# Quantized FFN on VectorE: the rounding offset taken off in the activations instead of by column sums, with another start and another last tile

**Trace summary.** How to read it: one execution, slowest core, us unless ns; L and a number is a source line. 1 busy time by engine, 2 the same in 40 slices (tenths; PEclk the granted TensorE clock), 3 DMA queues, 4 the chain that set the end, 5 groups by cost and what they waited for, 6 DMA issues and landing times.

```text
span 1386.7 us, 19890 instructions; the slowest of 8 cores (1379.2 to 1386.7 us)
## 1 busy us (share of the span) xinstructions
PE 1294.9 (93%) x6212; PEld 577.2 (42%) x6212; DVE 1024.3 (74%) x1510; ACT 783.8 (57%) x1122; POOL 132.9 (10%) x232
## 2 busy tenths in 40 slices
PE   2889999999986899999999999999999999999994
PEld 1344444444432344444444444444444444444441
DVE  4864776667672678888888788887888788887881
ACT  4578778985851655445554555545554555545530
POOL 3130022101111000001000010000000010000000
PEclk9999999999998999999999999999999999999997
DMA  9899299945848255546764466556867466434625
GB/s 293 252 298 311 77 283 307 275 138 158 237 122 190 80 108 116 98 92 120 127 123 93 101 123 137 101 92 113 120 137 94 93 124 142 88 62 77 88 44 91
DMA packets 253400, 198.49 MB, mean 143 GB/s; under 512 B 211824, under 2 KB 220016, under 8 KB 253040
## 3 DMA queue, kind: packets, MB, share of 16 engines
q0 software_dynamic: 32384, 118.51, 31.8%
q1 hardware_dynamic: 220912, 78.71, 30.0%
HBM read 105.96 MB, written 41.94 MB: 107 GB/s over the span
## 4 chain that ended last, share of the span: by engine, by line
PE 60%; DVE 4%; DMA 2%; ACT 1%; DVEq 1%; issue 1%; SPq 1%; POOL 0%; ACTq 0%; POOLq 0%
PE pp L849 30%; PE p L870 29%; PE pp L845 1%; DMA bl<-ln2b 1%; DVE u L743 1%; DVE ta L745 1%; DVEq L726 1%; DMA atl<-at_scr 1%; ACT qx L811 1%; SPq L693 1%; DVE u L724 0%; DVE outf L766 0%; ACT h L794 0%; DVE outf L768 0%; DVE ta L739 0%
## 5 line engine op out<-in xcount | busy, mean ns | idle before, releaser
L849 PE MATMUL pp<-w1t,xf 128*128 128x512 fp8e4 x2048 | 457.7, 382 | 0.0
L870 PE MATMUL p<-w2f,qx2f 128*128 128x512 fp8e4 x1984 | 435.3, 380 | 4.7 <-DMA qx2f<-qx 4.7
L619 PE MATMUL pa<-xrf,wqt 128*128 128x512 bf16 x1536 | 344.5, 385 | 6.8 <-ACT xrf L500 2.8
L811 ACT ACTIVATE qx<-u,cst,st_s 128x1024 f16<-128x1024 f32 x128 | 148.4, 1230 | 273.8 <-DVEq L751 273.8
L849 PEld LDWEIGHTS pp<-w1t,xf 128*128 128x128 bf16 x2048 | 196.3, 98 | 244.7 <-issue 20.7
L870 PEld LDWEIGHTS p<-w2f,qx2f 128*128 128x128 f16 x1984 | 194.5, 98 | 240.6 <-issue 7.9
L619 PEld LDWEIGHTS pa<-xrf,wqt 128*128 128x128 bf16 x1536 | 150.9, 99 | 187.8 <-issue 18.8
L794 ACT ACTIVATE h<-pp,st_d 128x1024 bf16<-128x1024 f32 x128 | 142.5, 1114 | 130.5 <-PE pp L849 130.5
L724 DVE SCALAR_TENSOR_TENSOR u<-h,ta,g 128x4096 f32<-128x4096 bf16 x32 | 143.3, 4478 | 4.0 <-ACT qx L811 4.0
L803 ACT ACTIVATE sqj<-h 128x1024 bf16<-128x1024 bf16 x128 | 135.3, 1057 | 19.2 <-ACT h L794 0.9
L743 DVE SCALAR_TENSOR_TENSOR u<-u,ta,bl 128x4096 f32<-128x4096 f32 x32 | 143.5, 4485 | 2.7 <-issue 0.4
(11 more groups left out here) (120 smaller groups left out, 884.8 us busy)
## 6 DMA issues: line engine op xcount, KB each, us to landing
wst<-w POOLq DMA_DIRECT2D x44, 512.0 KB, 6.7
xb<-x SPq DMA_DIRECT2D x36, 512.0 KB, 7.9
w2f<-w POOLq DMA_DIRECT2D x32, 512.0 KB, 11.3
out<-xb POOLq DMA_DIRECT2D x32, 512.0 KB, 7.9
out<-outf POOLq DMA_DIRECT2D x32, 512.0 KB, 6.6
xb<-x POOLq DMA_DIRECT2D x28, 512.0 KB, 8.7
at_scr<-atb SPq DMA_DIRECT2D x16, 512.0 KB, 5.9
u<-w POOLq DMA_DIRECT2D x14, 512.0 KB, 7.3
```

The source lines that it names most:

```text
L619: mm = t.matmul(PS[3 * (s % 2) + q][:, :], WQT[:, 3 * j + q, c, :], XRF[:, i % 2, c, :], start=(c == 0), stop=(c == 7))
L811: sc.activation(QX2[:, 1024 * c:1024 * (c + 1)], U2[:, 1024 * c:1024 * (c + 1)], ACT.Identity, bias=CST[:, 2:3], scale=ST_S2[:, r:r + 1]). ...
L849: mm = t.matmul(o[h], XF1[:, r, k, :], W1T[:, k, 1024 * c + 512 * h:1024 * c + 512 * (h + 1)], start=False, stop=(k == 7))
L870: mm = t.matmul(P[:, 512 * h:512 * (h + 1)], QX2F[:, r, k, :], W2T[:, k, 512 * h:512 * (h + 1)], start=(k == 0), stop=(k == 31))
```

**Timings so far.**

| what | us |
|---|---|
| median of the runs | 1388.15 |
| the profiled execution, time / span of its slowest core (5) | 1388.25 / 1386.7 |
| spans of the 8 cores | 1379.2 to 1386.7 |
| PE / DVE / ACT busy | 1294.9 / 1024.3 / 783.8 |
| idle of PE before L870, by the DMA qx2f<-qx | 4.7 |
| first matmul of `second(0)` / of `second(29)` starts | 496.95 / 1323.09 |
| landing of the two constant loads g<-ln2g, bl<-ln2b at the start of stage B | 12.3, 17.7 |

**Reference program.**

```
xn  = layernorm(x)
out = x + attn(xn) + ffn(xn)
attn: rmsnorm, one 1024x3072 product, q * scan(sigmoid(a), kv) over the tokens
ffn:  h = layernorm(xn); h = bitlinear(h, w1, b1)      # 1024 -> 4096
      h = gelu(h); h = layernorm(h); h = bitlinear(h, w2, b2)   # 4096 -> 1024
bitlinear(x, w, b): x rounded to -127..127 by its row's maximum,
                    w rounded to -1, 0, 1 by its mean; product, scaled back, + b
```

**Change tried.** VectorE no longer waits for the norm constants G2 and BL2 at the start of stage B, but in `ln2(0)`. TensorE's `column_sums()` and VectorE's `offset()` are gone. ScalarE's rounding goes to `QX2O` (fp16), and VectorE takes 1536 off it into `QX2` (bf16) in four passes (`quant2`), which the transposes then read. `finish` is one operation instead of two. `ATL` has two buffers. In the last tile `ln2` does its first pass in four parts, `second` works on one half of the columns after the other, and `finish_last` adds the attention to x in `XB` ahead, then the product's halves, and each half is stored plainly by SyncE and by ScalarE; x of that tile is no longer stored by GpSimd.

```diff
 @blkB.vector
-                v.wait_ge(s_g2l, 32)
                 def ln2(n):
...
+                    if n == 0:
+                        v.wait_ge(s_g2l, 32)
+                    parts = 4 if n == NTL - 1 else 1
+                    for c in range(parts):
+                        e = slice(H // parts * c, H // parts * (c + 1))
+                        if n >= 1:
+                            v.wait_ge(s_r2, 4 * (n - 1) + (c + 1 if n == NTL - 1 else 4))
+                        v.scalar_tensor_tensor(U2[:, e], H1[:, r, e], TA[:, 2:3], G2[:, e],
+                                               A.subtract, A.mult).then_inc(s_h1f, 1)
+                    if n == NTL - 1:
+                        quant2(n - 1)
...
+                def quant2(n):
+                    for c in range(4):
+                        v.wait_ge(s_r2, 4 * n + c + 1)
+                        if n >= 1:
+                            v.wait_ge(s_qt[c], 16 * n)
+                        v.tensor_scalar(QX2[:, 1024 * c:1024 * (c + 1)], QX2O[:, 1024 * c:1024 * (c + 1)],
+                                        -HALF, None, A.add).then_inc(s_q2, 1)
...
                 def finish(n):
...
-                    v.tensor_tensor(OUTF[:, r, :], P[:, :], CS[:, :], A.add).then_inc(s_p2, 1)
-                    v.drain()
-                    v.scalar_tensor_tensor(OUTF[:, r, :], OUTF[:, r, :], ST_D2[:, n % 4:n % 4 + 1], ATL[:, :],
+                    v.scalar_tensor_tensor(OUTF[:, r, :], P[:, :], ST_D2[:, n % 4:n % 4 + 1], ATL[:, r, :],
                                            A.mult, A.add).then_inc(s_of, 1)
+                def finish_last():
+                    n = NTL - 1
+                    x_ready(v, n)
+                    v.wait_ge(s_atl[1], 16 * 16)
+                    v.tensor_tensor(XB[:, 3, :], XB[:, 3, :], ATL[:, 1, :], A.add).then_inc(s_xa, 1)
+                    v.drain()
+                    for h in range(2):
...
+                        v.scalar_tensor_tensor(XB[:, 3, c], P2[:, c], ST_D2[:, n % 4:n % 4 + 1], XB[:, 3, c],
+                                               A.mult, A.add).then_inc(s_of, 1)
                 ln1_scales(v, 2)
                 ln1_quant(v, 2)
-                offset()
                 for n in range(NTL - 2):
                     ln2(n)
                     if n >= 1:
                         finish(n - 1)
+                    quant2(n)
                     if n + 3 < NTL:
                         ln1_scales(v, n + 3)
                 ln2(NTL - 2)
                 ln2(NTL - 1)
                 finish(NTL - 3)
+                quant2(NTL - 1)
                 finish(NTL - 2)
-                finish(NTL - 1)
+                finish_last()
 @blkB.scalar
...
-                    sc.activation(QX2[:, 1024 * c:1024 * (c + 1)], U2[:, 1024 * c:1024 * (c + 1)], ACT.Identity,
+                    sc.activation(QX2O[:, 1024 * c:1024 * (c + 1)], U2[:, 1024 * c:1024 * (c + 1)], ACT.Identity,
                                   bias=CST[:, 2:3], scale=ST_S2[:, r:r + 1]).then_inc(s_r2, 1)
...
+                sc.wait_ge(s_of, NTL + 1)
+                sc.dma_start(rows(out_h, NTL - 1)[:, 512:1024], XB[:, 3, 512:1024]).then_inc(s_last, 16)
 @blkB.tensor
...
+                    if n == NTL - 1:
+                        for h in range(2):
+                            for c in range(4):
+                                if h == 0:
+                                    t.wait_ge(s_qt[c], 16 * (n + 1))
+                                for k in range(8 * c, 8 * (c + 1)):
+                                    mm = t.matmul(P2[:, 512 * h:512 * (h + 1)], QX2F[:, r, k, :],
+                                                  W2T[:, k, 512 * h:512 * (h + 1)],
+                                                  start=(k == 0), stop=(k == 31))
+                            mm.then_inc((s_mh, s_m2)[h], 1)
+                        return
...
-                column_sums()
                 first(0)
                 first(1)
```

More of the change, by code:

```diff
@@ L137, in build_program @@
         s_r2 = SEM("s_r2")
-        s_cs = SEM("s_cs")
-        s_csm = SEM("s_csm")
-        s_p2 = SEM("s_p2")
+        s_q2 = SEM("s_q2")
         s_qt = [SEM(f"s_qt{c}") for c in range(4)]
@@ L143, in build_program @@
         s_of = SEM("s_of")
-        s_atl = SEM("s_atl")
+        s_atl = [SEM("s_atl0"), SEM("s_atl1")]
+        s_xa = SEM("s_xa")
+        s_mh = SEM("s_mh")
+        s_last = SEM("s_last")
         s_xo = [SEM(f"s_xo{r}") for r in range(4)]
@@ L159, in build_program @@
         CST = SB("cst", [128, 3], F32)
-        ONB = SB("onb", [128, 128], BF16)
         SW = SB("sw", [128, 4], F32)
@@ L352, in _ @@
                 v.memset(CST[:, 2:3], HALF)
-                v.memset(ONB[:, :], 1.0)
                 v.memset(ONES[:, :], 1.0)
@@ L629, in build_program @@
             U2 = S("u2", [128, H], F32)
-            CS = S("cs", [128, D], F32)
             SQJ = S("sqj", [128, 2, D], BF16)
@@ L633, in build_program @@
             BL2 = S("bl2", [128, H], BF16)
-            QX2 = S("qx2", [128, H], FP16)
-            QX2F = S("qx2f", [128, 2, 32, 128], FP16)
-            ATL = S("atl", [128, D], BF16)
+            QX2O = S("qx2o", [128, H], FP16)
+            QX2 = S("qx2", [128, H], BF16)
+            QX2F = S("qx2f", [128, 2, 32, 128], BF16)
+            ATL = S("atl", [128, 2, D], BF16)
             OUTF = S("outf", [128, 2, D], F32)
@@ L670, in _ @@
                     store_x(n)
-                for n in range(NTL + 1):
+                for n in range(NTL):
                     if n + 6 < NTL:
@@ L675, in _ @@
                         accumulate(n - 1)
-                    if n + 6 < NTL:
+                    if n + 6 < NTL - 1:
                         store_x(n + 6)
                 for r in range(2):
-                    g.wait_ge(s_acc[r], 16 * 16)
+                    g.wait_ge(s_acc[r], 16 * (16 - r))
             @blkB.sync
@@ L683, in load_at @@
                 def load_at(n):
-                    if n >= 1:
-                        sync.wait_ge(s_of, n)
-                    sync.dma_start_transpose(ATL[:, :], at_h[:, 128 * n:128 * (n + 1)]).then_inc(s_atl, 16)
+                    if n >= 2:
+                        sync.wait_ge(s_of, n - 1)
+                    sync.dma_start_transpose(ATL[:, n % 2, :], at_h[:, 128 * n:128 * (n + 1)]).then_inc(s_atl[n % 2], 16)
                 def sp_qx2(n):
                     for c in range(4):
-                        sync.wait_ge(s_r2, 4 * n + c + 1)
+                        sync.wait_ge(s_q2, 4 * n + c + 1)
                         if n >= 2:
@@ L697, in _ @@
                 load_at(0)
+                load_at(1)
                 sp_xf(sync, 2)
@@ L700, in _ @@
                     sp_qx2(n)
-                    if 1 <= n < NTL - 2:
-                        load_at(n)
+                    if n >= 1 and n + 1 < NTL:
+                        load_at(n + 1)
                     if n + 3 < NTL:
                         sp_xf(sync, n + 3)
-                load_at(NTL - 2)
-                load_at(NTL - 1)
+                sync.wait_ge(s_of, NTL)
+                sync.dma_start(rows(out_h, NTL - 1)[:, 0:512], XB[:, 3, 0:512]).then_inc(s_last, 16)
                 for r in range(2):
-                    sync.wait_ge(s_acc[r], 16 * 16)
+                    sync.wait_ge(s_acc[r], 16 * (16 - r))
+                sync.wait_ge(s_last, 32)
             @blkB.vector
             def _(v):
-                v.wait_ge(s_g2l, 32)
                 def ln2(n):
@@ L751, in ln2 @@
                     v.drain().then_inc(s_vsc, 1)
-                def offset():
-                    v.wait_ge(s_csm, 1)
-                    v.tensor_scalar(CS[:, :], P2[:, :], -HALF, None, A.mult).then_inc(s_cs, 1)
-                    v.drain()
+                def quant2(n):
[5 more added lines that the diff above has]
+                                        -HALF, None, A.add).then_inc(s_q2, 1)
                 def finish(n):
@@ L761, in finish @@
                     v.wait_ge(s_m2, n + 1)
-                    v.wait_ge(s_atl, 16 * (n + 1))
+                    v.wait_ge(s_atl[r], 16 * (n // 2 + 1))
                     if n >= 2:
@@ L765, in finish @@
                     P = PP[0] if n == NTL - 2 else P2
-                    v.tensor_tensor(OUTF[:, r, :], P[:, :], CS[:, :], A.add).then_inc(s_p2, 1)
-                    v.drain()
-                    v.scalar_tensor_tensor(OUTF[:, r, :], OUTF[:, r, :], ST_D2[:, n % 4:n % 4 + 1], ATL[:, :],
-                                           A.mult, A.add).then_inc(s_of, 1)
+                    v.scalar_tensor_tensor(OUTF[:, r, :], P[:, :], ST_D2[:, n % 4:n % 4 + 1], ATL[:, r, :],
[5 more added lines that the diff above has]
+                    v.tensor_tensor(XB[:, 3, :], XB[:, 3, :], ATL[:, 1, :], A.add).then_inc(s_xa, 1)
+                    v.drain()
+                    for h in range(2):
+                        if h == 0:
+                            v.wait_ge(s_mh, 1)
+                        else:
```

(21 more changed lines are left out.)

**Predicted.** TensorE was taken to bound stage B's steady part at 28.49 us per tile; start 18 plus tail 7.5 minus middle 1, about 25 us off, gave 1363 us, range 1356 to 1371.

**Outcome.** The edit saved 1.3% of the run time.

The changed kernel takes 1370.26 us (median of 4 runs, 1369.51 to 1370.8) beside 1388.45 us for the kernel before in the same comparison; the ratio is 0.9869, with a 95% interval of 0.9855 to 0.9882. It is faster by 18.2 us; the forecast was 1363 us, 1356 to 1371. The profiled execution's slowest core is now core 0, with a span of 1368.3 us; the other cores have 1360.0 to 1367.8. In some executions of any of these kernels the cores of one die show a lower granted clock and take some per cent longer; the times and ratios given here leave these out.

The account below looks back on a forecast made before the run.

Parts of the forecast that it names:

- the start of the second stage: Start of stage B: without column sums (16 us) and VectorE's wait for norm constants (18.8 us), 18 us come off.
- VectorE's loop: Middle, per tile: `ln1_scales` to scale 23.2 us, rounding 4.64 and last pass make 28.3 to 28.6 us, level with TensorE's 28.49.
- the two-byte pass: Last pass of `quant2` in VectorE's loop: put at 0.4 us, where the pass reading four bytes takes 0.69.
- the middle: Stage B's 30 tiles: `quant2` waiting for ScalarE's four roundings should cost 0 to 3 us and only eat slack.
- The feared case: Middle: offset pass takes 1.2 us and waits, loop some 29.5 us, total about 1394 us; chance of slower 0.03.
- The tail: End of kernel: two buffers, one half-width operation after the product, plain stores and a four-part first pass take 7 to 8 us off.

**Why the prediction was right, and which term was off.**

**The main cause of the measured outcome is the start of the second stage.** The kernel before did two things side by side there: TensorE summed the columns of a weight for 16 us, and VectorE stood still until two norm constants had landed, to about 442 us. With both gone the first product of the second layer starts 19.8 us earlier on core 0 (477.02 for 496.85) and 15 us earlier on core 4. Counted from the stage's own first instruction it is 17.5 us on core 0 and 16.4 on average over the cores; the other 2.3 us on core 0 lie in the end of the first stage, which differs between the cores in any case (420.9 to 425.0 us before, 421.1 to 426.6 after). The forecast took 18 us off; in mechanism and in size this was right.

**Neither of the two was the cause by itself.** With the column sums alone put back the kernel took 1384.9 us, 3 us less than the kernel before and not told apart from it; with the wait for the constants alone put back it took 1388.2 us; with neither, 1370.26; with both, 1388. The two costs lay in each other's shadow: removing either one mostly lays the other bare. The forecast counted 16 us and 18.8 us and took about the larger, not the sum, which is what the runs show.

**VectorE's loop was sized rightly.** The forecast put the two-byte pass at 0.4 us and the loop of VectorE and ScalarE at 28.3 to 28.6 us a tile. The pass took 0.43 us, and with the output DMAs held the loop ran at 28.56 us without waiting for TensorE. With them held, the middle was the same as before on seven cores and 2.3 us longer on the eighth, within the forecast 0 to 3 us. The feared case, a pass of 1.2 us, did not come. The Trainium skill, "VectorE: DVE Perf Modes", section "The perf-mode tier table (the rule you actually need)", gives `tensor_scalar` four times the base rate on two-byte (bf16) data in SBUF and twice on fp32 data. The trace agrees in direction: 0.43 us for 1024 elements of fp16 to bf16 beside 0.69 us for fp32 to bf16.

**The step that failed is the middle: "it should cost 0 to 3 us over 30 tiles, and only eats slack".** It cost 7.9 us on the slowest core (834.24 us for 826.31). I had asked whether VectorE's work still fits, and not what the new order does to the transfers. The pass that frees the transposes now stands behind the operation that frees the accumulating store, so the transposes of a tile and GpSimd's store of the result, store of x and load of x start together. The median landing of a transpose on core 0 went from 3.4 to 8.1 us, SyncE took 14.8 us in the median to issue four of them instead of 5.45, and the second chunk came late in some tiles. With GpSimd's transfers held back until the transposes had landed, the landing was 3.4 us again, TensorE advanced 28.49 us a tile again on seven of the eight cores, and the time was 1361.75 us. That is shown. Not all of these transfers count alike: in the last tiles of the middle, where x is no longer stored or loaded, the accumulating store still starts with the transposes, and the second chunk lands 8.1 us after the first issue instead of 14.1, without a wait of TensorE. The same meeting forced into the kernel before raised the landing to 6.9 us but left its time at 1388.64, so the meeting alone is not enough: it also needs the changed kernel, in which the transfers drain more slowly (the load of x lands 10.9 us after its issue, and 9.0 us where the meeting was forced into the kernel before), and why they do is open.

The Trainium skill, "DMA: Bandwidth & Descriptors", section "Queues, rings and completion order", says that each DMA engine goes round the queues that have work, packet by packet, before it returns to the first. The trace agrees with that so far as it goes: SyncE's transposes and GpSimd's transfers are on two queues, and both got slower when together (the load of x took 11.9 us to land in the median, 8.7 in the kernel before and 8.0 with the transfers held back). Nothing here follows the single packets.

**One pause of TensorE cost more than its length.** After the longest wait of the middle (2.28 us) the other 48 products of the tile took 12.21 us instead of 10.52; the granted clock in that stretch of 100 us was 0.98 where it is 1.00 in the kernel before, so some of them ran at the lower of the two levels (1.2 and 2.4 GHz). The wait and the slow products make 4.0 of the 7.9 us. It is no rule: after each of the other 27 waits for transposes on the eight cores, 0.2 to 1.9 us long, the products ran at their usual pace, and with the column sums put back one core had a wait of 2.72 us that was followed by 10.52 us for 48 products.

**The tail was somewhat smaller than forecast: 5.6 us, not 7 to 8.** The end after VectorE's last operation did better than I thought, 2.5 us instead of 11.9. The plain store of a half lands 2.1 us after its issue, where the last accumulating store took 5.4; the larger part, about 5.5 us, is the last instruction on GpSimd's queue, called DRAIN in the trace, which in the kernel before ran after that landing and is now over before the last products are. The forecast did not name it. But the last tile's products start 37.2 us after those of tile 29, not 32.5: from the last scale to the first of these products it takes 10.0 us instead of 4.8. The pass to bf16 adds 0.43 us of that; the rest is again a meeting, since the finish of tile 29 stands just ahead of the last passes and lets an attention transpose (1.19 us on SyncE) and an accumulating store go first. With GpSimd's stores held back those 10.0 us were 6.6.

In sum 19.8 - 7.9 + 5.6 = 17.5 us on core 0, beside the forecast 18 - 1 + 7.5, about 25. The time of 1370.26 us lies 0.7 us below the upper end of the range given. The start carried the forecast; that the range still held with the middle off by 7 us is in part luck.

**What to carry to other kernels.**

When two waits run side by side, cost the removal of both, and of each alone: here either one, put back alone, took back most or all of what the removal of both had given. When a pass is put between a producer and a transfer, look not only at whether the engine has room for it, but at which other transfers the same engine frees at that moment; a wait that keeps patient transfers behind urgent ones cost nothing in the middle here and gave 8.5 us in all. At the end of a kernel look also at what an engine still runs after its last transfer: 5.5 us of the old tail were GpSimd's DRAIN. Slack of 10 us ahead of a use is not safe when the transfer's landing can go from 3.4 to 17 us.

**What the runs showed of the hardware that was not expected.**

- A DMA transpose of 128x1024 two-byte elements landed in 3.4 us (median, core 0) in the kernel before, and in 10.8 (at most 16.9) in the tiles where three 512 KB transfers of GpSimd started with it; with the accumulating store alone beside it, in 5.8. Its issue holds SyncE as well: four took 5.45 us in the kernel before and 13.1 us in the median in company (7.9 to 17.8), so what SyncE issues behind them moves too.
- The landing times spread between the cores of one execution: the same program had no wait for a transpose in the middle on core 4, and 6.6 us of such waits on core 2.
- A 256 KB plain store at the very end landed in 2.1 us; the last accumulating store of 512 KB in the kernel before took 5.4 us, and the DRAIN of GpSimd behind it 5.53 us more.
